# A two-layer graph attention kernel: TensorE's small transposes moved within its tiles, a few flags moved to GpSimd

**Profile.** How to read it: one execution, slowest core, us unless ns; L and a number is a source line. 1 busy time by engine, 2 the same in 40 slices (tenths; PEclk the granted TensorE clock), 3 DMA queues, 4 the chain that set the end, 5 groups by cost and what they waited for, 6 DMA issues and landing times.

```text
span 1481.3 us, 36591 instructions
## 1 busy us (share of the span) xinstructions
PE 1441.9 (97%) x12888; PEld 1268.5 (86%) x12888; DVE 1221.6 (82%) x2794; ACT 903.5 (61%) x772; POOL 363.5 (25%) x517
## 2 busy tenths in 40 slices
PE   8689899999999999999999999999999999999998
PEld 7668688888888888888888888888888888888887
DVE  5999888888888888988888888877777777777775
ACT  6998888888888888988888888863000000000000
POOL 0003232433333242433324233332111111111111
PEclk9899899999999999999999999999999999999999
DMA  9379999999999999999999999951111111111110
GB/s 326 131 246 364 350 343 341 338 349 331 338 351 325 352 330 348 341 342 344 333 350 327 354 341 336 344 159 48 64 53 56 61 53 55 55 55 59 53 53 25
DMA packets 160252, 348.94 MB, mean 236 GB/s; under 512 B 78464, under 2 KB 108032, under 8 KB 127456
## 3 DMA queue, kind: packets, MB, share of 16 engines
q1 hardware_dynamic: 154592, 335.78, 69.4%
q0 software_dynamic: 5056, 12.46, 2.2%
q10 hardware_dynamic: 576, 0.33, 0.2%
HBM read 302.38 MB, written 29.36 MB: 224 GB/s over the span
## 4 chain that ended last, share of the span: by engine, by line
PE 88%; DVE 4%; ACT 2%; issue 1%; POOL 1%; DMA 1%; DVEq 0%; ACTq 0%; POOLq 0%; SPq 0%
PE psum L1263 56%; PE psum L1352 29%; PE psum L1315 1%; DVE masks L838 1%; PE psum L1278 1%; POOL veps L1162 1%; DMA words<-codes 1%; PE psum L1272 0%; DVE edges L759 0%; ACT present L478 0%; ACT edges L486 0%; DVE edges L750 0%; POOL rstd L1164 0%; DVE codes L764 0%; ACT s_row L468 0%
## 5 line engine op out<-in xcount | busy, mean ns | idle before, releaser
L1263 PE MATMUL psum<-wts_neg,masks 128*128 128x258 f16 x3968 | 883.4, 274 | 0.5 <-DVE masks L838 0.5
L1263 PE MATMUL psum<-wts_pos,masks 128*128 128x258 f16 x3968 | 883.3, 273 | 0.0
L478 ACT ACTIVATE present<-adj_in,sig_bias 128x2048 fp8e3<-128x2048 int32 x256 | 504.1, 1992 | 1.9 <-DMA adj_in<-in_adj 1.9
L1263 PEld LDWEIGHTS psum<-wts_neg,masks 128*128 128x128 fp8e4 x3968 | 386.3, 97 | 51.9 <-issue 0.6
L1263 PEld LDWEIGHTS psum<-wts_pos,masks 128*128 128x128 fp8e4 x3968 | 387.4, 98 | 50.2
L1352 PE MATMUL psum<-s_row,masks 128*128 128x258 f16 x3584 | 411.1, 273 | 0.3 <-DVE masks L838 0.3
L1162 POOL TENSOR_TENSOR veps<-mv,eps 128x1 f32<-128x1 f32 x128 | 152.2, 1189 | 997.9 <-DVE mv L899 997.9
L1352 PEld LDWEIGHTS psum<-s_row,masks 128*128 128x128 fp8e4 x3584 | 349.0, 97 | 51.9 <-issue 0.5
L838 DVE TENSOR_SCALAR masks<-words 128x1024 uint16<-128x1024 uint16 x768 | 276.9, 429 | 73.0 <-DMA words<-codes 51.3
L486 ACT ACTIVATE edges<-s_row,neg_thr 128x2048 int8<-128x2048 f32 x128 | 255.2, 1995 | 66.8 <-DVE codes L764 66.5
L676 ACT ACTIVATE acc<-psum,scale_first 128x258 f32<-128x258 f32 x64 | 30.4, 477 | 414.6 <-PE psum L1352 353.3
(11 more groups left out here) (150 smaller groups left out, 953.9 us busy)
## 6 DMA issues: line engine op xcount, KB each, us to landing
adj_in<-in_adj SPq DMA_DIRECT2D x256, 1024.0 KB, 7.1
words_dram<-words SPq DMA_DIRECT2D x64, 256.0 KB, 6.3
present<-words_dram SPq DMA_DIRECT2D x64, 256.0 KB, 2.4
xh_dram<-scratch POOLq DMA_DIRECT2D x64, 128.0 KB, 5.2
wts_pos<-in_x SPq DMA_DIRECT2D x16, 256.0 KB, 8.9
x_res<-xh_dram SPq DMA_DIRECT2D x64, 64.0 KB, 1.7
out<-scratch SPq DMA_DIRECT2D x64, 64.0 KB, 1.6
x_res<-in_x POOLq DMA_DIRECT2D x62, 64.0 KB, 5.5
```

The source lines that it names most:

```text
L478: nc.scalar.activation(present[:, q, :].bitcast(FLAG), adj_in[:, q, :], ACT.Sigmoid, bias=sig_bias[:, 0:1], scale=64.0, saturate=False).th ...
L1263: last = nc.tensor.matmul(acc_ps[b][kind][:, 0:COLS], stationary(masks[:, b, kind], j), wts[:, j, :], start=(n == 0), stop=(n == TILES - 1))
```

**Timings so far.**

- time, median of 3 (range): 1482.62 us (1481.04 to 1482.70)
- profiled execution, its own time / its span: 1482.83 us / 1481.3 us
- TensorE matmuls busy: 1441.9 us (97%)
- VectorE busy: 1221.6 us (82%)
- ScalarE busy: 903.5 us (61%)
- GpSimd busy: 363.5 us (25%)
- presence flags, one quarter on ScalarE (L478), mean: 1992 ns, x256
- TensorE busy from 140 to 160 us / from 160 to 180 us: 15.47 of 20 us / 18.02 of 20 us
- granted TensorE clock from 140 to 160 / 160 to 180 / 180 to 200 us: 0.94 / 0.80 / 1.00
- TensorE busy in every stretch looked at from 180 to 800 us: all of it

**Task.**

```python
h = x @ W.T + b_W
e = (h @ a1)[:, None] + (h @ a2)[None, :] + b_a
e = where(e > 0, e, 0.2 * e)
x = layernorm(x + softmax(where(adj > 0, e, -9e15), axis=1) @ h)

H = x @ W_fc + b_fc
s = (H @ w1)[:, None] + (H @ w2)[None, :] + b_att
x = layernorm(x + softmax(where(adj > 0, s, -1e9), axis=1) @ H)
```

**Patch.** TensorE's transpose and h1 product of a row tile stand at block positions (50, 63) in tiles 5 to 12, (36, 58) in 13 to 20, (20, 42) in 21 to 28, (12, 32) in 29 to 36, and at (6, 24), as everywhere before, from tile 37 on; one loop becomes five. In tile 3, two h1 products stand later. GpSimd makes the flags of quarter 3 for tiles 1 to 3 in place of ScalarE, and ScalarE makes the negative-branch product of group step 4 in place of VectorE.

```diff
-        neg_on_dve = (0, 1, 3, 4, 6, 7)
+        neg_on_dve = (0, 1, 3, 6, 7)
...
+        flags_made = sem("flags_made")
...
+            def take_flags(t):
+                act.wait_ge(flags_made, t)
+                act.wait_ge(present_made, 4 * t + 3)
+                act.sem_inc(present_made, 1)
...
-            make_present(3, 1)
+            take_flags(1)
...
             make_present(0, 2)
+            y_neg(4)
             hi_neg_half(4)
...
-            make_present(3, 2)
+            take_flags(2)
...
-            make_present(3, 3)
+            take_flags(3)
...
             low_neg(0)
-            product_neg(4)
             low_pos(1)
...
+            for t in range(1, 4):
+                pool.wait_ge(adj_landed[3], 16 * t + 16)
+                pool.wait_ge(edges_high, t)
+                nc.gpsimd.tensor_scalar(present[:, 3, :], adj_in[:, 3, :], 0.0, 48.0, ALU.is_gt, ALU.mult).then_inc(
+                    flags_made, 1)
             pool.wait_ge(bias_in, 16 * BIASES)
...
+            STAGES = ((5, 13, (50, 63)), (13, 21, (36, 58)), (21, 29, (20, 42)), (29, 37, (12, 32)),
+                      (37, TILES - 3, (6, 24)))
+
-            def iteration(n, u=0):
+            def iteration(n, u=0, at=(6, 24)):
...
-                    jobs += [(8, lambda: make_h1(0, older=False)), (36, lambda: transpose_x1(1, 1)),
-                             (56, lambda: make_h1(1))]
+                    jobs += [(16, lambda: make_h1(0, older=False)), (36, lambda: transpose_x1(1, 1)),
+                             (58, lambda: make_h1(1))]
                 if n >= 4:
-                    at = (44, 62) if n == 4 else (6, 24)
...
-            for t in range(2, 5):
+            for t in range(2, 4):
                 iteration(t)
-            with pe.Fori(0, (TILES - 8) // 2) as u:
-                for k in range(2):
-                    iteration(k + 5, u)
+            iteration(4, at=(44, 62))
+            for begin, end, at in STAGES:
+                with pe.Fori((begin - 5) // 2, (end - 5) // 2) as u:
+                    for k in range(2):
+                        iteration(k + 5, u, at)
```

**Forecast.** TensorE was taken to bound the kernel, gapless from 180 us on, so only earlier losses could be won. Gains of about 11 us, less 1 to 2 us given back, gave 1473.2 us, range 1469.5 to 1478.0 us.

**Outcome.** New time over old: 1.0051, so slower.

The changed kernel takes 1489.04 us (median of 5 runs, 1487.81 to 1491.34) against 1482.52 us (median of 5) before: ratio 1.0051, 95% interval 1.0037 to 1.0064. It is slower by half a per cent. The profiled execution after took 1489.74 us, with a span of 1488.2 us against 1481.3 us before, so there are 6.9 us to explain.

The account below looks back on a forecast made before the run.

Parts of the forecast that it names:

- the prediction's term for the first 110 us: First 110 us: ScalarE sheds three 2.0 us flags, takes VectorE's product; tiles 1, 2 masks perhaps 1 us earlier.
- just in time: First 110 us: GpSimd, though slow, starts flags right after the edges of the tile before and should not be late.
- the prediction's strongest case for a slower kernel: VectorE, ScalarE and codes' transfer never beat TensorE's 14.4 us a tile; masks keep it waiting, GpSimd flags hold ScalarE; 1484 us.
- the largest gain: Tile 5's transpose, block 6 to 50: removes 6.5 us waiting, 2.8 us low clock, 9.3 us together.
- what comes back: Tile 7's transpose at block 50: slack of 1 to 3 us, which late words can use up; 1 to 2 us lost.

**Why the prediction was wrong.**

The prediction said 1473.2 us (range 1469.5 to 1478.0) and faster with a chance of 0.90; the kernel takes 1489.04 us against 1482.52 us before.

**The main cause.** GpSimd's three flag passes of 2048 columns hold up VectorE in the first 115 us, where VectorE feeds the shares of tiles 0 and 1 (the two tiles that TensorE multiplies piece by piece while their weights are still being made). The 512-column codes instruction beside each pass takes 4.87 us instead of 0.69 us, 12.5 us for the three, and TensorE reaches tile 2 12.3 us later than before. With the flags back on ScalarE and all else as changed, the kernel took 1482.15 us; with the same flags made on GpSimd in passes of half the width, 1482.48 us, and the two codes instructions that began inside a pass took 1.41 us. Passes of 960 columns on GpSimd whose result nobody reads, beside TensorE's new positions alone, made that kernel 4.3 us slower. The near match of 12.5 and 12.3 us is partly chance: other stretched instructions of VectorE add to the first number, and one product less on VectorE takes from it. The Trainium skill, page "SBUF — State Buffer", section "SBUF: two separate sides", says that VectorE and GpSimd share one pair of SBUF ports as an exclusive lock: a VectorE instruction in a two-port mode, or with two SBUF inputs while GpSimd's instruction reads SBUF, and GpSimd's instruction block each other, and whichever starts first holds the pair for its whole length. The trace agrees that VectorE blocks: each of the three codes instructions began inside a pass. It differs in the length: the first codes instruction ended at 63.96 us, while the pass ran to 66.01 us, and a product with two inputs in the midst of the second pass took its usual 1.21 us. Yet the small copy behind each codes instruction, or behind that product, ended 0.05 to 0.06 us after its pass.

**The step that failed** is the prediction's term for the first 110 us. It counted what the change moved away from ScalarE and VectorE, asked of GpSimd only whether its flags would be "just in time", and expected masks of tiles 1 and 2 about 1 us earlier, which went into the sum as a gain. Masks of tile 1 were begun at 89.95 us instead of 82.59 us, those of tile 2 at 118.33 us instead of 106.46 us: 7.4 and 11.9 us later. What GpSimd does to VectorE while it runs was in no term of the sum, nor in the prediction's strongest case for a slower kernel, which spoke of flags that hold up ScalarE. The flags were in fact in time, 7 to 16 us before VectorE took them up, and ScalarE has no wait for GpSimd in that stretch. Flags in half passes kept GpSimd busy for 8.3 to 10.3 us a quarter, longer than the 7.2 to 8.2 us of the full ones, and that kernel was 6.6 us faster: lateness was not the cause.

**The step that held** is the largest gain. The transpose of tile 5 moved from block 6 to block 50, and the prediction took 6.5 us of waiting and 2.8 us of low clock off, and 0.8 us in tile 3. With TensorE's positions alone, the lead over the kernel before grew by 0.8 us from the transpose of tile 2 to that of tile 3, fell by 0.4 us to tile 4, and grew from 1.1 us at tile 4 to 10.5 us at tile 6: 9.3 us, as forecast. The granted clock from 160 to 180 us was 1.00 there, where the kernel before had 0.80.

**A term that was mis-sized** is what comes back. The prediction took 1 to 2 us off, for the thin slack with which the rows are made before the transpose of tile 7. At tile 7 the kernel with the positions alone lost only 0.6 us; the rest came later. Between tile 6 and tile 37 the changed kernel lost 5.1 us, and the kernel with the positions alone 5.8 us, from 10.5 to 4.7 us ahead. As the transposes move forward from block 50 to block 6 in four steps, they meet rows that aren't there yet: with the positions alone, the one in tile 21 waited 2.0 us, and the 44 matmuls behind it took 6.51 us instead of 4.84 us at a granted clock of 0.74. From tile 20 to tile 22 it lost 3.9 of its 5.8 us. A late position lets TensorE run ahead of VectorE, ScalarE and the transfers; it makes these no faster. From 370 us to that wait the chain went through the transfer of the codes (8.33 us), the masks and the edges, not through TensorE. The prediction named this, other engines that never catch up, only as the way to a slower kernel, and with waits for masks; with the positions alone TensorE waited 3.4 us for normalised rows behind tile 2, and 0.8 us for masks. Alone it is not enough for that: the positions alone took 1478.59 us, ratio 0.9971 (0.9960 to 0.9982). Nor is block 6 always safe from tile 37 on: with the flags back on ScalarE another 1.8 us was lost between tile 37 and the end, with half passes 2.5 us.

**The sum** as measured in spans: 12.3 us lost in the shares, 10.4 us won in tiles 3 to 5, 5.1 us given back, and so 7.0 us slower, against the 6.9 us of the two spans. The forecast had about -1, -10 and +1 to +2 us for the three, where plus is a loss.

**The product on ScalarE** has a price that depends on its company. Where ScalarE made all flags, it made the kernel 3.6 us slower (1482.15 against 1478.59 us), and tile 2 3.4 us later; VectorE then waited for ScalarE's weights (1.32 and 1.22 us). Where GpSimd made the flags, the product cost nothing: with it back on VectorE tile 2 started 0.3 us later, and the kernel took 1492.27 against 1489.04 us. Whether it gains those 3.2 us is not shown, since the runs of the two overlap, and in their traces the kernel with the product on VectorE is even 1.3 us ahead at tile 37 and falls behind only after it.

**What stays open.** The stretch of a codes instruction grows from 0.7 us beside 1024 columns to 4.2 us beside 2048, far more than twofold, and the same product was untouched in the midst of a full pass but took 2.06 us when it began 0.3 us into a half pass. Why is not shown by these runs. That the others gained at all behind TensorE was measured: of the 10.5 us that TensorE was ahead at tile 6 with the positions alone, 4.7 us were kept to the end. What sets the pace of the others was only read from chains.

**What to carry to other kernels.**

Before work goes to an engine that seems free, ask which engine it will block while it runs, and whether that one is at its limit in just this stretch: here VectorE was busy all the time, and one wide pass on GpSimd cost it 3.6 to 4.9 us and spared ScalarE 2 us. If it must go there, cut it into narrower passes and look for stretched instructions in the other engine's timeline, since a blocked engine is counted as busy. A wait that is moved to a later place in a tile is won for good only as far as the producers catch up before the place moves forward again.

**What the runs showed of the hardware.**

- A VectorE instruction of 0.69 us (two inputs, 512 columns of uint32) took 4.87 to 4.89 us beside a GpSimd compare of 2048 columns of int32, 1.41 us beside one of 1024, and 1.35 us beside one of 960. Copies of 16 columns that followed inside a pass of 2048 columns took 1.05 and 2.18 us instead of 0.20 us and ended with the pass.
- GpSimd needs much longer for a compare than ScalarE: 7.2 to 8.2 us for 2048 columns against 2.0 us, and 3.9 to 6.0 us (median 4.5) for 1024, so half the width isn't half the time, here beside a busy VectorE. Spans on GpSimd are rough.
- After an idle stretch of only 2.0 us ahead of the transpose of tile 21, 44 matmuls took 6.51 us instead of 4.84 us, at a granted clock of 0.74, so the low clock added 1.7 us to a wait of 2.0 us.
